# One unit of the gather between the turn of the sums and the spread of a1

**Profiler page.** How to read it: one execution, slowest core, us unless ns; L and a number is a source line. 1 busy time by engine, 2 the same in 40 slices (tenths; PEclk the granted TensorE clock), 3 DMA queues, 4 the chain that set the end, 5 groups by cost and what they waited for, 6 DMA issues and landing times.

```text
span 2533.0 us, 29974 instructions
## 1 busy us (share of the span) xinstructions
PE 2204.2 (87%) x10953; PEld 1843.8 (73%) x10954; DVE 1230.3 (49%) x1882; ACT 780.5 (31%) x1062; POOL 450.6 (18%) x378
## 2 busy tenths in 40 slices
PE   3997762778878649999999999999999989999997
PEld 1554441233333239999999989999999989999997
DVE  7887657887786453332232342333232342334335
ACT  0133224676677432121121141121221231212212
POOL 0000002787779610000000000000000000000000
PEclk9999885899889869999999999999999999999999
DMA  0133332211011142333243432333323423434332
GB/s 17 45 85 90 90 88 65 69 31 31 16 31 31 51 145 70 100 109 105 88 117 88 110 105 83 97 93 101 116 79 110 120 84 96 118 106 132 104 99 79
DMA packets 138639, 215.04 MB, mean 85 GB/s; under 512 B 87580, under 2 KB 87818, under 8 KB 138513
## 3 DMA queue, kind: packets, MB, share of 16 engines
q1 hardware_dynamic: 99179, 147.28, 20.3%
q0 software_dynamic: 39344, 66.16, 9.0%
HBM read 182.38 MB, written 30.62 MB: 84 GB/s over the span
## 4 chain that ended last, share of the span: by engine, by line
PE 57%; DMA 5%; DVE 2%; ACT 2%; issue 0%; SPq 0%; ACTq 0%; DVEq 0%
PE banks L1101 29%; PE banks L1073 26%; DMA w_raw<-in_L_gnn_w_root_dram 3%; DVE w_lo L1342 1%; ACT w_hi L1221 1%; DMA s_x<-x_tiles 1%; PE banks L1136 0%; PE banks L1110 0%; DMA emb_raw<-in_L_gnn_w_rel_dram 0%; PE banks L1123 0%; PE banks L1154 0%; DVE h_lo L1373 0%; ACT accT L1249 0%; DVE tail_stats L1392 0%; DVE back L1390 0%
## 5 line engine op out<-in xcount | busy, mean ns | idle before, releaser
L1073 PE MATMUL banks<-ct_in,h_hi 125*128 125x416 f32 (+1 forms) x1710 | 604.5, 353 | 0.6 <-ACT accT L1206 0.6
L1073 PE MATMUL banks<-ct_in,h_lo 125*128 125x416 f32 (+1 forms) x1710 | 603.3, 353 | 0.0
L1101 PE MATMUL banks<-g_hi,w_hi 128*128 128x416 f32 (+1 forms) x1440 | 517.1, 359 | 22.0 <-DVE g_lo L1364 22.0
L1101 PE MATMUL banks<-g_lo,w_hi 128*128 128x416 f32 (+1 forms) x1440 | 513.3, 356 | 0.0
L1101 PE MATMUL banks<-g_hi,w_lo 128*128 128x416 f32 (+1 forms) x1440 | 512.5, 356 | 0.0
L1342 DVE TENSOR_TENSOR w_lo<-w_raw,w_hi 128x768 fp32r<-128x768 f32 (+1 forms) x228 | 227.8, 1000 | 467.3 <-ACT w_hi L1221 467.3
L849 PE MATMUL head_sums<-pw,x 125*65 125x512 f32 x720 | 299.1, 564 | 59.1 <-POOL pw L647 49.2
L1221 ACT CAST w_hi<-w_raw 128x768 fp32r<-128x768 f32 (+1 forms) x228 | 197.8, 868 | 450.1 <-PE banks L1101 354.7
L1073 PEld LDWEIGHTS banks<-ct_in,h_lo 125*128 125x128 f32 x1710 | 323.7, 189 | 4.3
L647 POOL TENSOR_TENSOR pw<-y,csum 125x1250 f32<-125x1250 f32 x120 | 313.6, 2658 | 74.3 <-PE head_sums L849 68.8
L1073 PEld LDWEIGHTS banks<-ct_in,h_hi 125*128 125x128 f32 x1710 | 322.5, 189 | 4.1 <-ACT accT L1206 0.8
(11 more groups left out here) (189 smaller groups left out, 1544.3 us busy)
## 6 DMA issues: line engine op xcount, KB each, us to landing
w_raw<-in_L_gnn_w_rel_dram SPq DMA_DIRECT2D x117, 384.0 KB, 3.1
ct_in<-s_ct POOLq DMA_DIRECT2D x18, 2031.2 KB, 28.4
w_raw<-in_L_gnn_w_rel_dram SPq DMA_DIRECT2D x54, 448.0 KB, 3.9
ct_in<-s_ct POOLq DMA_DIRECT2D x9, 2041.0 KB, 28.6
s_ct<-ct_stage SPq DMA_DIRECT2D x30, 610.4 KB
w_raw<-in_L_gnn_w_root_dram SPq DMA_DIRECT2D x39, 384.0 KB, 3.1
w_raw<-in_L_gnn_w_root_dram SPq DMA_DIRECT2D x18, 448.0 KB, 5.7
low_spread<-s_low SPq DMA_DIRECT2D x12, 610.4 KB
```

What stands on the lines that cost most here:

```text
L1073: ins = nc.tensor.matmul(pb[0:rows, PA, 0:s.w], a, b, start=j == 0, stop=j == len(pairs) - 1)
L1101: ins = nc.tensor.matmul(pb[:, m, 0:s.w], a, b, start=s.first and j == 0, stop=s.last and j == len(parts) - 1)
```

**Old kernel.**

| What | Before |
|---|---|
| Median time of three | 2536.57 us |
| Time of the profiled execution | 2534.83 us |
| Span of the profiled execution | 2533.0 us |
| TensorE (PE) busy | 2204.2 us, 87% |
| VectorE (DVE) busy | 1230.3 us, 49% |
| ScalarE (ACT) busy | 780.5 us, 31% |
| GpSimd (POOL) busy | 450.6 us, 18% |
| Mean granted TensorE clock | 0.944 |
| GpSimd's `pw` (L647) | 120 of 2658 ns, 313.6 us busy |
| VectorE's `y` (L774) | 120 of 1517 ns, 180.9 us busy |
| VectorE's division of a head (L779, L781, L784) | 0.16, 0.22 and 0.83 us |
| Idle before `pw` | 74.3 us, of which 68.8 us until a gather ended |

**Computes.**

```python
ft = einsum('nhd,ed->nhe', hh, W_fc)
a1 = einsum('nhd,hd->nh', ft, attn_l)
a2 = einsum('nhd,hd->nh', ft, attn_r)
e = leaky_relu(a1[src] + a2[dst], negative_slope=0.2)
m = segment_max(e, dst)
ee = exp(e - m[dst])
denom = segment_sum(ee, dst)
alpha = ee / denom[dst]
agg = segment_sum(alpha[:, :, None] * ft[src], dst)
res = einsum('nhd,ed->nhe', hh, W_res)
return relu((res + agg).reshape(n, H * D))
```

**Patch.** In head h, `spread(h + 3)` is issued on TensorE after the gather of unit 6 instead of after that of unit 5. `spread_r1(h + 1)` and `turn_sums(h - 1)` stay behind unit 5. Nothing else changes: the same instructions with the same waits run on all engines.

```diff
@@ -876,8 +876,8 @@
                     spread_r1(h + 1)
                     if h >= 1:
                         turn_sums(h - 1)
-                    if h + 3 < H:
-                        spread(h + 3)
+                if s == 6 and h + 3 < H:
+                    spread(h + 3)
                 if s == NT - 1 and h + 2 < H:
                     turn_low(h + 2)
                 if h == H - 1 and s == 3:
```

**Effect.** Faster: a run takes 2.3% less time than it did.

The changed kernel takes 2479.05 us, the median of four (2478.86 to 2480.09), against 2536.59 us before. The ratio is 0.9769 (95% interval 0.9752 to 0.9786). The direction was as forecast, but the time lies 19 us under the forecast of 2498 and outside its range of 2490 to 2509.

The account below looks back on a forecast made before the run. GpSimd, held once per head by TensorE's order, was taken to set the attention stage's pace, with VectorE the next limit. Eight heads at 4.8 us save 38 us, giving 2498 us, range 2490 to 2509.

Parts of the forecast that it names:

- The direction: Whole kernel: faster, chance 0.95; same 0.03, slower 0.02.
- GpSimd's wait as what holds the stage: Attention stage: GpSimd sets the pace, standing 8.19 us for unit 6's gather, held up once per head by TensorE's order.
- The length of the moved gather: Unit 6's gather, set into the gap: some 4.4 us with slow first matmuls, 2.7 us at the mean pace.
- The gain per head: Heads with a spread of a1: 4.8 us saved each, from 36.8 us against head 9's 32.0 us.
- second estimate: Attention head after the change: VectorE's 30.9 us of work, some 32 to 33 us with its wait for r1.
- The count of heads: Attention stage: the stall with a spread comes eight times, heads 1 to 8, 8 x 4.8 = 38 us.
- VectorE as the next limit: Attention heads: VectorE then limits, ten y of 1.52, ten maxima of 1.45, 1.2 us dividing; 32 to 33 us with waiting.
- The feared loss: Late spread of a1 delays VectorE's maxima and next r1, some 1 us a head, 2545 us; slower had chance 0.02.

**Why the direction was right and the gain too small.**

**The main cause.** Before the change, GpSimd stood still once per head because the gather that frees its third buffer was held back twice over: by TensorE's order and by TensorE's clock. Between the turn of the sums and the spread of a1 TensorE waited 2.0 us for VectorE, and in that stretch its granted clock fell to 1.2 GHz (0.50 from 720 to 724 us in the head shown), so that the spread and the gather behind it ran slowly. The change takes the wait and the spread out of the gather's way (it starts 2.23 us after the turn's start instead of 6.20) and the clock stays at 2.4 GHz from head 2 on (the gather takes 2.3 us instead of 4.4). GpSimd's wait for gathers falls from 68.8 to 8.1 us in all, and the kernel from 2536.59 to 2479.05 us.

**The clock is a cost of its own; this is shown.** With the order of before and seven wide, useless matmuls in TensorE's wait, the kernel took 2518.3 us against 2535.1, and its gathers at this place began nearly as late as ever (6.01 us after the start of the turn for 6.20). So a part of the gain of about 17 us (13 to 27) needs no change of order at all. The other way round, with the wait put back ahead of the gather in the changed kernel, it took 2510.2 us: a wait of 1.9 us cost GpSimd 3.5 us, of which 1.4 us was the slower gather. By the Trainium skill, "TensorE: Matmul & The Clock Gate", section "What's actually happening", the clock has two states and the chip chooses between them by how busy TensorE was recently; the trace agrees in the two levels, 0.50 and 1.00, and a fall behind a wait of 2.0 us fits the choice. A fall behind a stretch in which TensorE was busy for 3.83 of 4 us, told in the last section, is not explained by busy time alone.

**GpSimd's wait as what holds the stage: right.** The prediction said that GpSimd sets the pace and is held once per head by TensorE's order, 8.19 us in the head shown, and that the gather would begin right behind the turn. It does, at 703.60 with the turn begun at 701.37 and lasting 2.40.

**The length of the moved gather: shorter than both values.** The prediction left open whether it takes 4.4 us at the slow pace or 2.7. From head 2 on it takes 2.3; in heads 0 and 1 of the changed kernel it still takes 3.8 and 3.6. The prediction mentioned the slow pace without asking what made it slow. In the other heads the slowness belonged to the gap that the change removes.

**The gain per head: the step that failed.** The prediction took 4.8 us a head from the difference of two heads of the kernel before: 36.8 us for one with a spread and 32.0 us for head 9, which has none and in which GpSimd waits 2.05 us. Neither was a fair end of the scale. The heads with a spread take 36.8 and 38.2 us, mostly by turns (the gathers of units 4 and 5 take 4.67 us in the one kind and 6.11 in the other), 37.4 on average between head 1 and head 8 (261.70 us for seven). And head 9 itself began with slow gathers: its units 4 and 5 took 6.11 us where the changed kernel needs 4.67, which is all of the 1.4 us between its wait of 2.05 us and the 0.64 us of the same place after. The true gain is 37.4 - 30.7 = 6.7 us a head. That the prediction's second estimate, a limit by VectorE at 32 to 33 us, lay near the 32.0 us of head 9 was chance: the two were too long for different reasons.

**The count of heads: one was missed.** The prediction counted heads 1 to 8. But head 0 had a stall at the same place as well: no sums are turned there, yet the last piece of its spread waited 4.14 us for VectorE's third y, with the gather behind it. There GpSimd goes on at 459.63 instead of 464.95. The whole account, by the start of GpSimd's unit 9: 5.3 us in head 0, 4.2 from there to head 1 (35.84 for 31.63), 47.0 over the next seven heads (261.70 for 214.75) and 1.4 from head 8 to head 9, in sum 57.8 us, against 57.5 in the measured times.

**VectorE as the next limit: wrong.** The prediction said that VectorE would then hold a head at 32 to 33 us. A head takes 30.7, and the records put GpSimd first. In the eight heads from 491.26 to 736.66 us of the kernel after, GpSimd is busy for 237.04 of 245.40 us (97%) and VectorE for 234.11 (95%). GpSimd never waits there for a `y`, only for gathers, 8.1 us in all, and TensorE's gathers wait in their turn for GpSimd's `pw` (19.0 us). VectorE waits for 11.1 us for TensorE's spreads of r1 and a1. Head 9, the first without a spread of a1, was at a granted clock of 1.00 in three kernels that can be compared. With GpSimd's addition cut to a tenth in the changed kernel, which takes 1.25 us of work from GpSimd, it took 29.84 us for 30.65. With the order of before and TensorE's wait filled, VectorE had 26.25 us of work in it instead of 29.36 and GpSimd the same 29.6, and it took 30.59 us. So in head 9 GpSimd's own work was the limit. For the heads before it this is argued from the waits and busy times and not shown, as the run with the shortened addition also lost clock there (2483.5 us in all, mean granted clock 0.947 for 0.956). VectorE is close behind: only 0.81 of the 1.25 us came back.

The size was wrong as well. The prediction added up the rows' durations, 1.52 for y and 1.45 for a maximum, and got 30.9 us of work for VectorE. In the timeline of after, a y starts at 696.41, the maximum behind it at 697.84 and another maximum at 699.22: they follow each other at 1.43 and 1.38 us. Ten of each and 1.2 us of dividing are 29.3 us, and VectorE's busy time in head 9 is 29.36. The Trainium skill, "Perfetto Trace Analysis", section "DVE / Act Engine Instruction (TENSOR_ADD, Activation, etc)", says that the reported end is the acknowledgement of the last write, and that the next instruction may start to prefetch ahead of it; these rows agree.

**The feared loss: didn't come.** The late spread was to hold VectorE's maxima back. In the heads shown it waits 0.46 us there after the change, 0.64 before, and over all heads 32.1 us for 32.8.

**What to carry to other kernels.**

Where a row of TensorE takes twice as long as its like, look up the granted clock of that stretch before the row is used as a duration: a wait of 2 us there can cost as much again in what follows. Take the reference for "how fast it could go" from a stretch at the full clock, average over all repetitions when they alternate, and look through the first and last ones for the same stall in another guise. For an engine that is nearly full, add up the distances between starts and not the durations. And before one engine is named as the next limit, compare the busy time per repetition of all of them: here GpSimd's 29.6 us stood beside VectorE's 29.4.

**What the runs showed of the hardware that was not expected.**

- The clock can fall with hardly a pause ahead. With GpSimd's addition shortened, TensorE was busy by its records for 3.83 of the 4 us ahead, with the spread of r1 over 2 rows and twenty small matmuls of 65 columns, and the gather behind them still ran at 1.2 GHz (3.96 us for 2.3).
- Two fillings of the same wait of 2.0 us did not do the same. Sixteen short records (65 rows, 60 columns, 1.11 us in all, with 1.05 us of waiting left) did not keep the clock from falling, and the time was unchanged (2535.6 us). Fourteen over 125 rows and 160 columns (2.07 us, filling the wait) kept the gather behind at 2.3 us in seven of eight heads; with one more fall, at units 4 and 5 of another head, the kernel took 2518.3 us. Whether it was their length or their kind no run here shows.
- A pause of 2.0 us ahead of unit 4 stands in heads 2 to 10 of the kernel before and of the changed one. In the kernel before the gathers behind it were slow in the heads shown at 708 and 783 us (6.11 us for two units), in the changed kernel not (4.67). With TensorE's wait put back and filled they were slow again. So the same pause can be free or cost 1.4 us.
- Less work on another engine can make a kernel slower: with 1.25 us a head less for GpSimd the pause ahead of unit 4 shrank to 0.8 us or less, the clock fell at unit 6, and the kernel took 4.5 us more. Why the clock fell there stays open.
